# An attention block with TensorE fed by extra matmuls ahead of the first row maxima, and eight PSUM banks shared out anew

## The diff under test

TensorE gets more dummy transposes ahead of its early pieces (19 at the start instead of 14, 4 ahead of the first layernorm transpose instead of 7, and new 7 ahead of the first Q projection and 45 ahead of the first maxima), and one dummy matmul of 512 columns, which repeats a score, behind each of the first twelve banks of maxima. The bank count goes from three to two for maxima and from two to three for exponential scores, with the waits that belong to them. The lists of all four engines are new: the projections of the second batch now stand behind the first maxima, not ahead of them. GpSimd's early fills of V and of the maxima's parts move later, the small load of c is issued first on its queue, and a wait ahead of the last gates moves up by one piece. The lists are cut in the diff.

```diff
--- before.py
+++ after.py
@@ -35,6 +35,8 @@
 CW = 32
 VW = DK + 1
 CLEARS = 4
+WARM = {"first": 19, "lnT1": 4, "q": 7, "max": 45}
+WARM_BANKS = 12
 
 
 def order(text, first={}):
@@ -50,37 +52,38 @@
 
 
 PE_ORDER = order("""
-mod lnT1 q k lnT1 mod2 q max*4 v max*2 k max*7 maxT max*4 v max exp*2 max*3 exp*2 max exp*2 max maxT exp max*4 exp*2 max*2
-exp*2 max*2 exp max exp*2 pv exp maxT exp max*2 pv max exp ga max*2 exp pv max exp lnT1 exp max exp pv max exp max exp max
...
+mod lnT1 q k mod2 v max*5 lnT1 max*5 k max*3 maxT max*2 q max*2 v exp max*2 exp max exp max exp max exp*2 max*2 maxT exp
+max*2 exp*2 max exp max*4 exp*2 pv max exp*2 max maxT exp max*2 exp pv*2 max*2 exp lnT1 max exp max exp pv max c0 max exp max
...
 """)
 ACT_ORDER = order("""
-ones_k silu lnT1 q k mid_q mid_k load lnT1 q diag mid_q k v maxT mid_k exp*6 maxT exp*6 v exp*4 maxT exp*7 lnT1 exp bias
-exp*2 maxT exp*4 q exp out_copy exp k exp*4 maxT mid_q mid_k exp*6 outT exp*4 lnT1 maxT out_copy exp*2 k exp*5 outT exp mid_k
...
+silu ones_k lnT1 q k mid_q mid_k load lnT1 v k maxT q mid_k exp mid_q exp*6 maxT exp*4 v diag exp*2 bias exp*3 maxT exp*2
+lnT1 exp*2 c0 exp*6 maxT exp k exp mid_k exp*5 lnT1 out_copy q exp*3 maxT exp mid_q exp*6 k exp maxT exp*8 out_copy exp*2
...
 """)
 DVE_ORDER = order("""
-stat1 silu mod apply1 stat1 q k lo_q lo_k apply1 mod2 q max*11 k max*20 stat1 max*4 apply1 max*6 ga max*3 stat1 max*6 q max k
-max apply1 max*17 k max*22 q max*3 norm max*25 wo max*15 norm max*3 stat2 max*3 apply2 max*6 wo max*4 stat2 max*2 apply2
...
+stat1 silu apply1 mod q k lo_q lo_k stat1 mod2 apply1 max*13 k max*3 q max*14 stat1 max*5 apply1 max*11 stat1 max*2 k max*3
+apply1 max*7 q max*15 k max*6 ga max*12 q max*20 norm max*25 norm max*2 wo max*6 stat2 max wo max apply2 max*5 stat2 max norm
...
 """)
 POOL_ORDER = order("""
-consts rstd1*2 clear*2 lo_q clear max_parts clear halve_u lo_k max_parts mask*2 max_parts rstd1 mask*2 max_parts mask*2 rstd1
-max_parts mask lo_q lo_k mask max_parts mask*2 max_parts mask*2 max_parts lo_k mask max_parts mask*2 lo_q max_parts mask*2
...
+rstd1 consts clear*2 rstd1 clear v_clear max_parts clear max_parts mask lo_k lo_q mask halve_u max_parts rstd1 mask max_parts
+mask*2 rstd1 mask max_parts lo_k lo_q max_parts mask*3 max_parts mask*2 max_parts mask lo_k mask max_parts mask*2 lo_q
...
 """, {"lo_q": 1, "lo_k": 1})
 
 SHARED = ("mod", "mod2", "c0", "ga", "lnT1", "q", "k", "v", "maxT", "outT", "attnT", "wo", "lnT2",
@@ -179,14 +182,14 @@
         def bank(name):
             return ctx.enter_context(nc.psum_tensor(name, [P, 512], F32))
 
-        ps_max = [bank(f"ps_max{n}") for n in range(3)]
-        ps_exp = [bank(f"ps_exp{n}") for n in range(2)]
+        ps_max = [bank(f"ps_max{n}") for n in range(2)]
+        ps_exp = [bank(f"ps_exp{n}") for n in range(3)]
         ps_out = bank("ps_out")
         ps_shared = [bank(f"ps_shared{n}") for n in range(2)]
 
         ps_half = [ps_shared[SHARED_AT[kind, B - 1] % 2] for kind in ("last_half0", "last_half1")]
-        ps_gate = ps_max
-        ps_piece = [*ps_exp, ps_out, *ps_half, *ps_max]
+        ps_gate = [*ps_max, ps_exp[2]]
+        ps_piece = [*ps_exp[:2], ps_out, *ps_half, *ps_gate]
 
 
         x_in = [sem(f"x_in{b}") for b in range(B)]
@@ -306,10 +309,7 @@
 
             nc.gpsimd.memset(Qst[:, 0].rearrange("p h s -> p (h s)").bitcast(F32), 0.0).then_inc(qst_clear, 1)
             nc.gpsimd.memset(ones[:], 1.0).then_inc(ones_made, 1)
-            nc.gpsimd.memset(m_half[:], -0.5)
-            link(nc.gpsimd.memset(mparts[:], 0.0))
-            nc.gpsimd.memset(Vst[:, :, :, :, 1:3], 0.0)
-            nc.gpsimd.memset(Vst[:, :, :, :, 0:4:3, DK:VW], 1.0).then_inc(v_ones, 1)
+            link(nc.gpsimd.memset(m_half[:], -0.5))
             for kind, n in POOL_ORDER:
                 if kind in ("rstd1", "rstd2"):
 
@@ -318,8 +318,13 @@
                     link(nc.gpsimd.tensor_scalar(rstd[:, m % 2, 0], meanvar[:, m % 2, :, 1], EPS, None, ALU.add))
                     nc.gpsimd.tensor_tensor(out=rstd[:, m % 2, 1], in0=rstd[:, m % 2, 0], in1=m_half[:],
                                             op=ALU.pow).then_inc(ln_rstd, 1)
+                elif kind == "v_clear":
+
+                    nc.gpsimd.memset(Vst[:, :, :, :, 1:3], 0.0)
+                    nc.gpsimd.memset(Vst[:, :, :, :, 0:4:3, DK:VW], 1.0).then_inc(v_ones, 1)
                 elif kind == "consts":
 
+                    link(nc.gpsimd.memset(mparts[:], 0.0))
                     link(nc.gpsimd.memset(mask[:], 0.0))
                     nc.gpsimd.tensor_copy(ident_b[:], ident[:])
                     nc.gpsimd.affine_select(out=mask[:], in_=mask[:], compare_op=ALU.is_ge, fill=MASKED, base=S - P,
@@ -376,8 +381,8 @@
                 return nc.scalar.activation(out_, src, ACT.Tanh, scale=0.5 if i < 2 else 1.0,
                                             bias=bias or (half_bias[:, i:i + 1] if i < 2 else bias_cols[:, 2:3]))
 
+            act.dma_start(c_cols[:], c).then_inc(c_in, 16)
             act.dma_start(x_sb[:, 0, 2:4], x[0, 2 * P:4 * P].rearrange("(i p) d -> p i d", p=P)).then_inc(x_in[0], 16)
-            act.dma_start(c_cols[:], c).then_inc(c_in, 16)
             act.dma_start(wmod_sb[:], wmod[:, :]).then_inc(wmod_in, 16)
             nc.scalar.preload_act_table(ACT.Exp)
 
@@ -387,7 +392,7 @@
                     if k == 0 and g >= 2:
                         act.wait_ge(out_filled, g - 1)
                     act.wait_ge(exp_filled, n + 1)
-                    nc.scalar.activation(Pr[:, g % 2, k], ps_exp[n % 2][:], ACT.Exp, scale=SCALE).then_inc(exp_drained, 1)
+                    nc.scalar.activation(Pr[:, g % 2, k], ps_exp[n % 3][:], ACT.Exp, scale=SCALE).then_inc(exp_drained, 1)
                 if (kind, n) == ("load", 0):
                     act.wait_ge(qst_clear, 1)
                     act.wait_ge(kst_set, 1)
@@ -552,7 +557,7 @@
                     if k == 0 and g >= 2:
                         dve.wait_ge(max_split, g - 1)
                     dve.wait_ge(max_filled, n + 1)
-                    pb = ps_max[n % 3]
+                    pb = ps_max[n % 2]
                     m = negm[:, g % 2]
                     for h, i, c0, w in max_bank(k):
                         last = nc.vector.tensor_tensor_reduce(
@@ -725,23 +730,26 @@
                     nc.tensor.transpose(ps_exp[1][:, 0:P], ident[:], ident[:])
 
             pe.wait_ge(ident_made, 1)
-            keep_running(14)
+            keep_running(WARM["first"])
             for kind, n in PE_ORDER:
-                if (kind, n) == ("lnT1", 0):
-                    keep_running(7)
+                if n == 0 and kind in WARM:
+                    keep_running(WARM[kind])
                 if kind == "max":
 
                     g, k = divmod(n, NBANK)
                     b, h0 = g // GB, HG * (g % GB)
                     if k == 0:
                         wait_stacks(pe, b, h0 // (2 * HL))
-                    if n >= 3:
-                        pe.wait_ge(max_drained, n - 2)
-                    pb = ps_max[n % 3]
+                    if n >= 2:
+                        pe.wait_ge(max_drained, n - 1)
+                    pb = ps_max[n % 2]
                     for h, i, c0, w in max_bank(k):
                         last = nc.tensor.matmul(pb[:, c0:c0 + w], Qst[head_rows(h), b % 2, (h0 + h) // 2, P * i:P * (i + 1)],
                                                 Kst[head_rows(h), b % 2, (h0 + h) // 2, 0:w], start=True, stop=True)
                     last.then_inc(max_filled, 1)
+                    if n < WARM_BANKS:
+                        nc.tensor.matmul(ps_exp[h % 2][:], Qst[head_rows(h), b % 2, (h0 + h) // 2, 0:P], Kst[head_rows(h), b % 2, (h0 + h) // 2],
+                                         start=True, stop=True)
                     continue
                 if kind == "exp":
 
@@ -749,10 +757,10 @@
                     b, h0 = g // GB, HG * (g % GB)
                     if k == 0:
                         pe.wait_ge(mrow_stored[g % 2], 16 * (g // 2 + 1))
-                    if n >= 2:
-                        pe.wait_ge(exp_drained, n - 1)
+                    if n >= 3:
+                        pe.wait_ge(exp_drained, n - 2)
                     for h, j, c0, w in exp_bank(k):
-                        last = nc.tensor.matmul(ps_exp[n % 2][:, c0:c0 + w], Kst[head_rows(h), b % 2, (h0 + h) // 2, P * j:P * (j + 1)],
+                        last = nc.tensor.matmul(ps_exp[n % 3][:, c0:c0 + w], Kst[head_rows(h), b % 2, (h0 + h) // 2, P * j:P * (j + 1)],
                                                 Qst[head_rows(h), b % 2, (h0 + h) // 2, P * j:S], start=True, stop=True)
                     last.then_inc(exp_filled, 1)
                     continue
@@ -873,8 +881,8 @@
                 for i in tiles:
                     last = nc.tensor.matmul(ps_half[c][:, P * i:P * (i + 1)], attnT[:, P * i:P * (i + 1)], wo_gated[:, n], start=True, stop=True)
                 last.then_inc(last_wo, 1)
```

(43 more changed lines are left out.)

## The program it belongs to

```python
# x: (4, 512, 128), 16 heads of 8; mod = silu(c) @ wmod gives sa, ca, ga, sb, cb, gb for each batch
h = layernorm(x) * (1 + ca) + sa
Q, K, V = heads(h @ WQ), heads(h @ WK), heads(h @ WV)
score = Q @ K^T / sqrt(8) + causal_mask            # 512 x 512 for each batch and head
score = exp(score - max(score, axis=-1))
x = x + ga * ((score / sum(score)) @ V) @ WO
h = layernorm(x) * (1 + cb) + sb
c = in_c
for t in range(4):                                  # the four batches are the steps of a scan
    f, i = sigmoid(h[t] @ wf.T + c @ uf.T + bf), sigmoid(h[t] @ wi.T + c @ ui.T + bi)
    c = f * c + i * tanh(h[t] @ wc.T + c @ uc.T + bc)
out = x + gb * tanh(h @ wo.T + c @ uo.T + bo)
```

## Where the time went without the edit

| quantity | value |
|---|---|
| time before, median of 3 runs | 212.09 us (211.28 to 215.63) |
| time of the profiled execution | 212.5 us |
| span of its profile | 210.8 us |
| TensorE busy (PE) | 186.4 us, 88% |
| VectorE busy (DVE) | 166.8 us, 79% |
| ScalarE busy (ACT) | 130.5 us, 62% |
| GpSimd busy (POOL) | 87.1 us, 41% |
| row maxima on VectorE, 256 pieces | 116.2 us, and 35.9 us for reading the accumulators |
| score matmuls on TensorE, first and second pass | 57.4 us and 55.4 us |
| products with V on TensorE | 45.5 us |
| fp32 projections to Q and K, 16 matmul records | 12.4 us |

### Its profile

The page is one execution under the profiler, slowest core; times in us unless marked ns, Lnnn a source line. Parts: engine busy times, 40 slices in busy tenths (PEclk is TensorE's granted clock), DMA queues, the critical chain, the costliest instruction groups (busy, mean ns, idle before and its releaser), DMA issues.

```text
span 210.8 us, 4255 instructions
## 1 busy us (share of the span) xinstructions
PE 186.4 (88%) x1343; PEld 84.5 (40%) x1344; DVE 166.8 (79%) x681; ACT 130.5 (62%) x259; POOL 87.1 (41%) x209
## 2 busy tenths in 40 slices
PE   6675786878999989999999999999999999969893
PEld 5524231521233333343343433434334434337771
DVE  2515669799699999999999999999999844145274
ACT  5033420376487797866979677888888669321551
POOL 8450125345343874446546423646353383202100
PEclk9999997665899999999999999999999999999999
DMA  5204361333000002320002321000000000000005
GB/s 150 74 9 145 108 191 48 102 101 105 2 6 2 0 24 93 103 84 21 2 5 71 105 93 50 5 2 6 2 2 3 2 2 3 0 0 2 0 28 174
DMA packets 13759, 10.15 MB, mean 48 GB/s; under 512 B 2972, under 2 KB 13468, under 8 KB 13724
## 3 DMA queue, kind: packets, MB, share of 16 engines
q1 hardware_dynamic: 11992, 8.89, 13.2%
q10 hardware_dynamic: 1744, 0.99, 1.6%
HBM read 2.23 MB, written 1.05 MB: 16 GB/s over the span
## 4 chain that ended last, share of the span: by engine, by line
PE 56%; DVE 24%; ACT 10%; issue 4%; DMA 2%; ACTq 2%; POOL 1%; POOLq 0%; DVEq 0%
DVE ps_max L558 15%; PE ps_out L774 13%; PE ps_exp L755 10%; PE ps_max L742 7%; ACT Pr L390 6%; PE ps_shared L803 5%; PE ps_shared L838 3%; PE ps_shared L834 3%; DMA wmod_sb<-in_wmod 2%; DVE negm L558 2%; PE ps_shared L808 2%; PE ps_shared L719 2%; DVE z_sb L609 2%; PE ps_shared L828 1%; PE ps_max L888 1%
## 5 line engine op out<-in xcount | busy, mean ns | idle before, releaser
L558 DVE CUSTOM_DVE_ANT_0 ps_max<-ps_max,mask 128x512 f32<-128x512 f32 (+3 forms) x256 | 116.2, 525 | 5.5 <-PE ps_max L742 5.4
L390 ACT ACTIVATE Pr<-ps_exp 128x512 f32<-128x512 f32 x160 | 88.9, 601 | 28.4 <-PE ps_exp L755 24.9
L360 POOL TENSOR_SCALAR_AFFINE_SELECT Pr<-Pr 128x256 f32<-128x256 f32 (+1 forms) x96 | 44.9, 500 | 50.3 <-ACT Pr L390 50.2
L742 PE MATMUL ps_max<-Kst,Qst 64*128 64x512 bf16 (+3 forms) x256 | 57.4, 324 | 5.2 <-DVE negm L558 4.8
L755 PE MATMUL ps_exp<-Qst,Kst 64*128 64x128 bf16 (+3 forms) x256 | 55.4, 312 | 3.1 <-ACT Pr L390 2.3
L774 PE MATMUL ps_out<-Pr,Vst 128*18 128x128 f32 (+3 forms) x512 | 45.5, 444 | 0.5 <-issue 0.5
L558 DVE DVE_READ_ACCUMULATOR2_ANT negm<- 128x1 f32 x256 | 35.9, 140 | 0.0
L742 PEld LDWEIGHTS ps_max<-Kst,Qst 64*128 64x128 bf16 x256 | 17.5, 97 | 34.4 <-DVE negm L558 20.6
L755 PEld LDWEIGHTS ps_exp<-Qst,Kst 64*128 64x128 bf16 x256 | 16.6, 95 | 36.1 <-ACT Pr L390 25.3
L774 PEld LDWEIGHTS ps_out<-Pr,Vst 128*18 128x18 f32 x512 | 9.8, 96 | 15.4 <-issue 13.2
L803 PE MATMUL ps_shared<-hT,w_qkv 128*128 128x512 f32 x16 | 12.4, 879 | 0.9 <-issue 0.9
(11 more groups left out here) (140 smaller groups left out, 212.3 us busy)
## 6 DMA issues: line engine op xcount, KB each, us to landing
Qst<-parts_sb SPq DMA_DIRECT2D x47, 64.0 KB, 2.1
Kst<-parts_sb SPq DMA_DIRECT2D x45, 64.0 KB, 2.1
out<-Pr SPq DMA_DIRECT2D x8, 128.0 KB, 1.8
x_sb<-in_x SPq DMA_DIRECT2D x3, 256.0 KB, 4.1
ffn_wT<-in_ffn SPq DMA_DIRECT2D x1, 512.0 KB, 3.9
wmod_sb<-in_wmod ACTq DMA_DIRECT2D x1, 384.0 KB, 5.2
Qst<-mrow ACTq DMA_DIRECT2D x16, 12.0 KB
w_qkv<-in_wqkv SPq DMA_DIRECT2D x1, 192.0 KB, 2.7
```

The source lines that it names most:

```text
L360: last = nc.gpsimd.affine_select(out=blocks, in_=blocks, compare_op=ALU.is_ge, fill=0.0, base=0, pattern=[[0, blocks.shape[1]], [1, P]], c ...
L390: nc.scalar.activation(Pr[:, g % 2, k], ps_exp[n % 2][:], ACT.Exp, scale=SCALE).then_inc(exp_drained, 1)
L558: last = nc.vector.tensor_tensor_reduce(out=pb[:, c0:c0 + w], in0=pb[:, c0:c0 + w], in1=mask[:, S - w:S], scale=-1.0, scalar=-MASKED, op0= ...
L742: last = nc.tensor.matmul(pb[:, c0:c0 + w], Qst[head_rows(h), b % 2, (h0 + h) // 2, P * i:P * (i + 1)], Kst[head_rows(h), b % 2, (h0 + h) ...
```

## On the chip

New time over old: 1.018, so slower.

The changed kernel takes 216.25 us (median of 4 runs, 214.77 to 218.21) against 211.69 us before: a ratio of 1.018 with a 95% interval of 1.013 to 1.023 (it leaves out disturbed executions, so it lies a little under the quotient of the medians). It is slower, by 1.3 to 2.3%, where 205 us was predicted. The profiled execution took 217.48 us, with a span of 215.7 us against 210.8.

What follows compares the result with a forecast made beforehand. Early on TensorE was taken as slowed by its clock, from 70 us VectorE and TensorE as both full. 212 - 2 - 5 - 1 + 3 - 0 = 207, less 2 for the lists: 205 us, range 198.5 to 212.5 us.

Steps and rivals of the forecast that it cites:

- First maxima 2 us earlier, by the clock: Before the first maxima: the two first projections take 1 us each instead of about 2 us, credited 2 us.
- A clock held up to 55 us, worth 5 us of backlog: TensorE's work up to 55 us shrinks by 8 us or more at full clock; 5 us credited, shortening the backlog behind 162 us.
- VectorE's gaps give 1 us: VectorE's small gaps, 1.5 us from 30 to 40 us, were credited with a gain of 1 us.
- Two maxima banks cost 3 us over the full stretch: Over 140 us of full VectorE, it runs dry behind each 1.02 us matmul pair or product batch; 3 us charged.
- The third exponential bank gives nothing: Three banks for exponential scores instead of two give back little, counted as 0 us.
- 2 us for lists made for a faster TensorE: The new orders of work, made for a faster TensorE, take 2 us off the sum, from 207 to 205 us.
- The rival named, 216 us: Clock stays low, 45 transposes take 10 us, delaying first maxima 3 us; banks cost 3 us more; slower overall given 0.14.

## Afterwards

### Why the prediction was wrong

The prediction was 205 us, with 198.5 to 212.5 us as its range; the kernel took 216.25 us. The main cause is that maxima have two PSUM banks instead of three. In the kernel before, with nothing else changed than two maxima banks and two exponential ones, the time rose from about 212 to 228.2 us, and with two and three banks to 228.4 us. With two maxima banks, the new lists of pieces win back 10 us of these 16 and the dummies 2 us more, which leaves the kernel 2% slower. What most of the loss consists of is VectorE without work: over groups 5 to 16 of the maxima (a group is four heads of one batch; there are 16) it idled 0.6 us before, 10.4 us with the banks alone and 4.6 us in the changed kernel.

The step that failed is the price of the banks together with their lists. The prediction charged 3 us for two maxima banks and took 2 us off for the new lists, 1 us in all. Measured from the old banks and lists with the new dummies (207.1 us) to the changed kernel, they cost 9 us. The dummies were credited 8 us (2 for the first maxima, 5 for the clock, 1 for VectorE's gaps) and by themselves gave 5. So of the 11 us between forecast and result 8 are from the banks and lists and 3 from the dummies.

Point by point, in the order of the prediction's sum:

- *First maxima 2 us earlier, by the clock.* Right in size (21.6 against 24.3 us), but the reason holds only for the old lists: there the dummies alone brought it from 24.3 to 21.2 us. In the new lists it comes from the order: with the old dummies, at half clock, the first maxima started at 21.8 us.
- *A clock held up to 55 us, worth 5 us of backlog.* This failed. The clock rose at once (two projections in 1.98 us instead of about 2 us each) and fell again behind 24 us: the granted clock reads 0.63 from 24 to 27 us and 0.50 from 27 to 30 us, that is 1.2 GHz, after 1.97 us of work in the 3 us before. From the first maxima to the end of the fourth group the kernel took 40.4 us instead of 37.1. Two banks bear on this as well: with three banks for maxima and two for exponential scores, and the new lists and dummies all but unchanged, the granted clock read 1.00 from 27 to 30 us and this stretch took 35.0 us. How much of the 5.4 us is the clock and how much the waits was not separated. Nor did the clock hold to 55 us with the old banks and lists: there it read 0.50 from 39 to 48 us, and the stretch took 2.1 us less than before. That the clock alone is not the main miss is shown by the changed kernel with other dummies, which held it at 1.00 from 24 to 41 us: groups 5 to 16 took 108.2 us, as without them, and the whole 216.96 us. The Trainium skill, page "TensorE: Matmul & The Clock Gate", Part 1, says that the slow clock is the default and that activity releases it. The trace agrees in the first 20 us, where the first two projections behind the dummies take 1.98 us; from 27 to 30 us it read 0.50 with TensorE busy 3.00 of 3.00 us.
- *VectorE's gaps give 1 us.* Wrong in sign: in groups 1 to 4 its idle time rose from 5.1 to 6.7 us. With the dummies alone it fell to 3.2 us.
- *Two maxima banks cost 3 us over the full stretch.* That VectorE runs dry was right, and the size was off. Groups 5 to 16 took 5.3 us more even with lists made for it, and 12.8 us more with the old lists. The 3 us were for the places where a matmul pair of 1.02 us or a batch of products stands between two banks of maxima. But VectorE had only 0.6 us of idle time in 103.1 us and TensorE 3.4 us, and now both wait: VectorE 9.4 and TensorE 12.0 us with the banks alone, 3.4 and 3.8 us in the changed kernel, 0.4 and 0.5 us before. The likely reason, which no run isolates, is that when both are full, a wait of one takes away the work with which the other would have caught up.
- *The third exponential bank gives nothing.* Right under the old lists (228.4 with it, 228.2 us without), and wrong under the new ones, which can't do without: with three banks for maxima and two for exponential scores they took 234.2 us, and TensorE waited 20.5 us for ScalarE.
- *2 us for lists made for a faster TensorE.* Unfounded: no row carried it. What can be measured is that with two maxima banks the new lists repair 10 us of what the banks break.

The rival named, 216 us, has the right time by luck: it went by a clock that stays low, by 45 transposes that take 10 us and delay the first maxima, and by 3 us for the banks. The transposes did not delay the first maxima; they took 5.08 us, at the full clock, and TensorE then waited 0.67 us for a DMA. The clock did not stay low at first, it fell later.

What the profile before could have told: from 70 to 90 us VectorE was busy 20.00 of 20 us and TensorE 19.08, which leaves little slack to pay for a missing buffer between just these two engines. The gain and the loss could also be priced apart: the dummies act up to the end of the fourth group, the banks on all 140 us of maxima. With the old banks and lists the dummies alone took 207.1 us, and that was inside the predicted range.

What stays open: how the 5.3 us behind the fourth group divide between waits and other effects. VectorE's idle time accounts for 4.0 us; it was also busy 1.3 us longer (103.77 against 102.50 us, with 437 and 436 records), and the clock was at half for some 3 us near 66 us. The lists' own share is not separated from that of the banks either, since no run has the new lists with three banks for maxima and three for exponential scores. And whether lists exist that need two maxima banks and cost nothing was not tried.

### What to carry to other kernels

Before taking a buffer away, look whether one of its two engines has slack. Here producer and consumer were both full, and a price from single long pieces was too low (3 us charged, 13 us measured over the full stretch with the lists unchanged). When a change joins several parts, price and try them apart: here the dummies gave 2.1% alone, and the banks and lists that came with them cost 4%. An order of work fixed in a list belongs to its buffer counts: either of the two sets of lists with the other's banks was 16 to 18 us slower than with its own.

### What the runs showed of the hardware

TensorE can be busy and its clock low all the same. From 24 to 41 us TensorE was busy 15.26 of 17 us in the changed kernel, at a granted clock of 0.60, and 14.86 of 17 us with dummies of four fp32 transposes on 128 rows in place of one bf16 matmul on 64 rows, at 1.00. Which property of the dummies does it (rows, type, or their longer time of work) was not told apart, and the dummies are not all of it: with the one bf16 matmul, but three maxima banks, the granted clock still read 1.00 from 27 to 30 us, where it read 0.50 with two.

The clock also fell in the middle of the full stretch when only the banks were changed. Windows of the kernel with the banks alone:

```profile
92.00:96.00 4.00, 3.76 (x19) 1.35 (x19) 2.35 (x10) 2.08 (x5) 1.59 (x7) 0.57 0.32 107
123.00:127.00 4.00, 4.00 (x25) 1.11 (x24) 2.42 (x10) 2.03 (x6) 1.35 (x3) 0.57 0.30 98
```

In the kernel before, both stretches read 1.00. The falls come behind short waits of TensorE for VectorE (0.51, 0.24 and 0.84 us ahead of the first, 0.28, 0.25 and 0.37 us ahead of the second); over groups 5 to 16 these waits were 12.0 us in 29, against 0.5 us in 3 before. The Trainium skill, page "TensorE: Matmul & The Clock Gate", section "A second HAM failure mode: psum-queue depth-cycling", says that short rests between groups of matmuls that go round the PSUM banks can make the clock swing. The trace agrees so far as that the falls come with such waits; the kernel before goes round its banks too, without a fall there.

The granted clock of a stretch can read 1.00 where TensorE still runs at half. In the kernel before it reads 1.00 from 21 to 24 us, and the projection in that stretch takes 2.05 us, as one at 0.50 does in the changed kernel (2.07 us). It helps to check such a row against the duration of a known matmul.
